# A sandwich block of attention and a mixture of experts on one core: fully unrolled streams, a shorter routing step on VectorE, rows copied by DMA, the residual kept in the output, token tiles combined in pairs

## The edit

The loops of the attention streams are written out as straight code, and the extra semaphore increments after waits (wait_apart) are gone. A unit of routing has 34 counted VectorE steps in the attention stage instead of 63: the inverse square roots of its layer norms are exp(-0.5 ln v) on ScalarE, the softmax is taken after the top 8 with the sums accumulated by the exponentials, and the running counts are added by small matmuls in PSUM (three turns instead of four). The steps stand at other places: the turns at steps 6, 8 and 12 instead of 11, 12, 13 and 16. Rows are replicated into the six copies by a DMA instead of a GpSimd copy; a batch's last two tiles are routed first, and read straight from the accumulator. The residual is written to the output tensor, and the normalised sums are added to it by an accumulating DMA from GpSimd. In the expert stage the units of the last batch start earlier and overlap, and tiles are combined in pairs, with GpSimd's addition of one tile cut in three. (In the expert stage the inverse square roots stay on VectorE.) After the last page, four pairs are summed, with ln and exp on ScalarE.

```diff
-TURNS = (11, 12, 13, 16)
+TURNS = (6, 8, 12)
...
-def wait_apart(eng, sem, value, passed):
-    eng.wait_ge(sem, value)
-    eng.sem_inc(passed, 1)
...
-    STEPS = 63
-    SLOW = ((22, 27), {23: (0, 1), 24: (2, 3), 25: (4, 5), 28: (6, 7), 29: (8, 9), 30: (10, 11)}, 31)
-    FAST = ((22, 30), {23 + n: (n,) for n in range(6)} | {31 + n: (6 + n,) for n in range(6)}, 36)
+    HEAD = ("stats1a", "stats1b", "mean1", "shift1", "res", "stats2a", "stats2b", "mean2", "shift2")
+    TAIL = ("top", "idx", "hit0", "hit1", "chosen", "rsum", "weight", "later", "over0", "over1", "place", "need", "before", "more",
+            "start", "base", "taken", "shift", "room", "laters", "overs", "placed", "here", "picked", "slotf")
+    NEAR = HEAD + TAIL
+    FAR = sum(((name,) if name[:4] != "mean" else (name, "var" + name[4:], "bits" + name[4:], "guess" + name[4:]) + tuple(r + name[4:] for r in
+              ("square_0_", "times_0_", "better_0_", "square_1_", "times_1_", "better_1_", "square_2_", "times_2_", "better_2_")) for name in HEAD), ()) + TAIL
...
-    def unit_load(self, sp, u, b, i):
-        sp.wait_ge(self.packed, u * 9 + 1)
-        sp.dma_start(self.rows[:], self.acc_d[b][:, bass.ds(i * TG, TG)]).then_inc(self.rows_in, DMA)
-        sp.wait_ge(self.x1_out, (u + 1) * DMA)
-        sp.dma_start(self.res[:], self.x_d[b][:, bass.ds(i * TG, TG)]).then_inc(self.rows_in, DMA)
-    def unit_store(self, sp, u, b, i):
-        sp.wait_ge(self.step, u * self.STEPS + 16)
-        sp.dma_start(self.x1_d[b][:, bass.ds(i * TG, TG)], self.res[:]).then_inc(self.x1_out, DMA)
+    def unit_load(self, sp, u, src=None):
+        if u:
+            sp.wait_ge(self.spread, u * TG * DMA)
+        sp.dma_start(self.rows[:], self.acc_d[u // self.units][:, self.tiles_of(u)] if src is None else src).then_inc(self.rows_in, DMA)
+        if u:
+            sp.wait_ge(self.x1_out, u * DMA)
+            sp.wait_ge(self.step, self.after(u - 1, "stats2b"))
+        sp.dma_start(self.res[:], self.x_d[u // self.units][:, self.tiles_of(u)]).then_inc(self.rows_in, DMA)
+    def unit_store(self, sp, u):
+        sp.wait_ge(self.step, self.after(u, "res"))
+        sp.dma_start(self.x1_d[u // self.units][:, self.tiles_of(u)], self.res[:]).then_inc(self.x1_out, DMA)
+    def spread_rows(self, sp, u, t):
+        if t == 0:
+            sp.wait_ge(self.step, self.after(u, "top"))
+        sp.wait_ge(self.sent, (u * 12 + 6 * t + 1) * DMA)
+        src = self.rows[:, t].unsqueeze(1).to_broadcast([P, TOPK, self.D])
+        sp.dma_start(self.copies[:, :, 0:self.D], src).then_inc(self.spread, DMA)
     def pool_start(self, pool):
         pool.wait_ge(self.const_in, 7 * DMA)
-        pool.sem_inc(self.packed, 1)
         pool.dma_start(self.mark_d, self.eid[:]).then_inc(self.sent, DMA)
-    def pool(self, pool, p, u, plan):
-        packs, sends, last = plan
-        if p in packs:
-            t = packs.index(p)
-            wait_apart(pool, self.sent, (u * 12 + 6 * t + 1) * DMA, self.passed)
-            if t == 0:
-                wait_apart(pool, self.step, (u + 1) * self.STEPS, self.passed)
-                pool.tensor_copy(self.slot[:], self.slotf[:]).then_inc(self.packed, 1)
-            pool.tensor_copy(self.copies[:, :, 0:self.D], self.rows[:, t].unsqueeze(1).to_broadcast([P, TOPK, self.D])).then_inc(self.packed, 1)
-            pool.tensor_copy(self.copies[:, :, self.D].bitcast(I32), self.dest[:, t]).then_inc(self.packed, 1)
-            pool.tensor_copy(self.copies[:, :, self.D + 1].bitcast(U32), self.idx[:, t, 0:TOPK]).then_inc(self.packed, 1)
-            pool.tensor_copy(self.copies[:, :, self.D + 2], self.top[:, t, 0:TOPK]).then_inc(self.packed, 1)
-        for n in sends.get(p, ()):
-            if n == 0:
-                wait_apart(pool, self.blank_in, 8 * DMA, self.passed)
-            if n in (0, 6):
-                wait_apart(pool, self.packed, u * 9 + 6 + 4 * (n // 6), self.passed)
-            at = bass.IndirectOffsetOnAxis(ap=self.slot[:, n // 6, n % 6:n % 6 + 1], axis=0)
-            pool.indirect_dma_start(self.xs_d, at, self.copies[:, n % 6], None).then_inc(self.sent, DMA)
-        if p == last:
-            pool.tensor_scalar(self.dest[:], self.dest[:], float(TG * P * TOPK), 0.0, ALU.add, ALU.add).then_inc(self.moved, 1)
-            wait_apart(pool, self.moved, u + 1, self.passed)
-    def act(self, act, p, u):
-        if p in (7, 11):
-            act.wait_ge(self.step, u * self.STEPS + (15 if p == 7 else 31))
-            src = self.rows if p == 7 else self.res
-            for t in range(TG):
-                act.activation(self.rows[:, t], src[:, t], ACT.Identity, bias=self.nb[:, t:t + 1], scale=self.rstd[:, t:t + 1]).then_inc(self.applied, 1)
-        if p == 15:
-            act.wait_ge(self.step, u * self.STEPS + 33)
-            act.activation(self.lg[:], self.lg[:], ACT.Exp).then_inc(self.exp_ok, 1)
+    def pool_slots(self, pool, u):
+        pool.wait_ge(self.step, self.after(u, "slotf"))
+        pool.tensor_copy(self.slot[:], self.slotf[:]).then_inc(self.packed, 1)
+    def pool_words(self, pool, u, t):
+        copies = self.copies
+        if t:
+            pool.wait_ge(self.sent, (u * 12 + 6 + 1) * DMA)
+        pool.tensor_copy(copies[:, :, self.D].bitcast(I32), self.dest[:, t])
+        pool.tensor_copy(copies[:, :, self.D + 1].bitcast(U32), self.idx[:, t, 0:TOPK])
+        pool.tensor_copy(copies[:, :, self.D + 2], self.top[:, t, 0:TOPK]).then_inc(self.packed, 1)
+    def pool_send(self, pool, u, n):
+        if u == 0 and n == 0:
+            pool.wait_ge(self.blank_in, 8 * DMA)
+        if n in (0, 6):
+            pool.wait_ge(self.spread, (u * TG + n // 6 + 1) * DMA)
+            pool.wait_ge(self.packed, u * 3 + 2 + n // 6)
+        at = bass.IndirectOffsetOnAxis(ap=self.slot[:, n // 6, n % 6:n % 6 + 1], axis=0)
+        pool.indirect_dma_start(self.xs_d, at, self.copies[:, n % 6], None).then_inc(self.sent, DMA)
+    def pool_move(self, pool, u):
+        pool.wait_ge(self.packed, u * 3 + 3)
+        by = -TG * P * TOPK if (u + 1) % self.units else (2 * self.tiles - TG) * P * TOPK
+        pool.tensor_scalar(self.dest[:], self.dest[:], float(by), 0.0, ALU.add, ALU.add).then_inc(self.moved, 1)
+        pool.wait_ge(self.moved, u + 1)
+    def act_root(self, act, u, k):
+        act.wait_ge(self.step, self.after(u, f"mean{k}"))
+        if u == 0 and k == 1:
+            act.wait_ge(self.ready, 1)
+        act.activation(self.var[:], self.mv[:, :, 1], ACT.Ln, bias=self.eps[:]).then_inc(self.root, 1)
+        act.wait_ge(self.root, u * 4 + 2 * k - 1)
+        act.activation(self.rstd[:], self.var[:], ACT.Exp, scale=-0.5).then_inc(self.root, 1)
+    def act_apply(self, act, u, k):
+        act.wait_ge(self.step, self.after(u, f"shift{k}"))
+        src = self.rows if k == 1 else self.res
+        for t in range(TG):
+            act.activation(self.rows[:, t], src[:, t], ACT.Identity, bias=self.nb[:, t:t + 1], scale=self.rstd[:, t:t + 1]).then_inc(self.applied, 1)
+    def act_soft(self, act, u):
+        act.wait_ge(self.step, self.after(u, "idx"))
+        act.activation(self.least[:], self.top[:, :, 0], ACT.Identity, scale=-1.0).then_inc(self.soft, 1)
+        act.wait_ge(self.soft, 2 * u + 1)
+        for t in range(TG):
+            act.activation(self.lg[:, t], self.lg[:, t], ACT.Exp, bias=self.least[:, t:t + 1], accum_out=self.sums[:, t:t + 1])
+        for t in range(TG):
+            last = act.activation(self.top[:, t], self.top[:, t], ACT.Exp, bias=self.least[:, t:t + 1])
+        last.then_inc(self.soft, 1)
...
+            pe.wait_ge(self.step, self.after(u, "chosen"))
+            for t in range(TG):
+                p = ps[:, t * E:(t + 1) * E]
+                pe.matmul(p, self.upper[:], self.chosen[:, t], start=True, stop=False)
+                if t:
+                    pe.matmul(p, self.ones[:], self.chosen[:, 0], start=False, stop=False)
+                pe.matmul(p, ident[:], self.count[:], start=False, stop=True)
+            p = ps[:, TG * E:(TG + 1) * E]
+            pe.matmul(p, self.ones[:], self.chosen[:, 0], start=True, stop=False)
+            pe.matmul(p, self.ones[:], self.chosen[:, 1], start=False, stop=False)
+            last = pe.matmul(p, ident[:], self.count[:], start=False, stop=True)
...
-                dve.wait_ge(step, w + 3)
-                dve.tensor_scalar(bits, var.bitcast(I32), 1, None, ALU.logical_shift_right).then_inc(step, 1)
...
-        elif n == 71:
-            dve.wait_ge(step, v + 32)
-            dve.tensor_tensor(lg[:], lg[:], self.over_row(self.mx[:]), ALU.subtract).then_inc(step, 1)
-        elif n == 76:
-            wait_apart(dve, self.exp_ok, u + 1, self.passed)
-            dve.tensor_reduce(self.sums[:], lg[:], AX.X, ALU.add).then_inc(step, 1)
-        elif n == 77:
-            dve.wait_ge(step, v + 34)
-            dve.reciprocal(self.rsum[:], self.sums[:]).then_inc(step, 1)
-        elif n == 78:
-            dve.wait_ge(step, v + 35)
```

(257 more changed lines are left out.)

568 lines of the change are left out of this document (231 added, 337 removed).

## The program it belongs to

```python
def block(x):                                          # x: (4, 1024, 256), float32
    h = _layernorm(x)
    q, k, v = (h @ w + b for w, b in ((w_q, b_q), (w_k, b_k), (w_v, b_v)))      # 16 heads of 128
    weights = softmax(where(causal, q @ k.T / sqrt(128), -1e10))
    x = x + _layernorm((weights @ v) @ w_o + b_o)
    h = _layernorm(x)
    scores = softmax(h @ gate_w.T)                     # 16 experts
    topk_w, topk_idx = top_k(scores, 6)
    y = sum(topk_w[e] * ((silu(h @ w_gate[e].T) * (h @ w_up[e].T)) @ w_down[e].T) for e in topk_idx)
    return x + _layernorm(y)
```

## Where the time went without the edit

| what | value |
|---|---|
| time, median of three runs | 2828.14 us (2822.97 to 2835.24) |
| profiled execution: time, span | 2829.61 us, 2827.7 us |
| instructions | 59075 |
| PE busy | 2498.3 us (88%) |
| PE weight load busy | 2290.1 us (81%) |
| DVE busy | 1898.8 us (67%) |
| ACT busy | 1472.5 us (52%) |
| POOL busy | 1219.6 us (43%) |
| granted TensorE clock, mean | 0.963 |

### Profiler output for the unedited kernel

The page is one execution under the profiler, slowest core; times in us unless marked ns, Lnnn a source line. Parts: engine busy times, 40 slices in busy tenths (PEclk is TensorE's granted clock), DMA queues, the critical chain, the costliest instruction groups (busy, mean ns, idle before and its releaser), DMA issues. The chain is left out here.

```text
span 2827.7 us, 59075 instructions
## 1 busy us (share of the span) xinstructions
PE 2498.3 (88%) x16960; PEld 2290.1 (81%) x16960; DVE 1898.8 (67%) x5343; ACT 1472.5 (52%) x3560; POOL 1219.6 (43%) x1478
## 2 busy tenths in 40 slices
PE   6999999899999988999998989999986998888882
PEld 6999998888888887888887888888876887887872
DVE  5666777676777767777777676777776655464444
ACT  4555555455555545455555455555554664554542
POOL 3333333234444343435253525352535456556553
PEclk9999999999999999999999999999998999999996
DMA  5232220201010102101010111010106445445454
GB/s 204 70 124 68 68 79 5 83 13 54 16 54 25 41 16 95 40 26 46 20 46 20 40 56 47 20 47 20 50 9 183 138 142 176 147 146 172 159 184 164
DMA packets 144429, 220.06 MB, mean 78 GB/s; under 512 B 48352, under 2 KB 105072, under 8 KB 143088
## 3 DMA queue, kind: packets, MB, share of 16 engines
q1 hardware_dynamic: 124112, 161.36, 18.4%
q0 software_dynamic: 20000, 54.86, 5.2%
HBM read 148.73 MB, written 97.12 MB: 87 GB/s over the span
## 5 line engine op out<-in xcount | busy, mean ns | idle before, releaser
L682 POOL TENSOR_SCALAR prob<-prob,rtotal 128x1024 f32<-128x1024 f32 (+7 forms) x512 | 383.0, 748 | 1206.6 <-DVE rtotal L865 1204.5
L914 DVE TENSOR_TENSOR pTl<-ps_t,pTh 128x512 fp32r<-128x512 f32 (+3 forms) x768 | 414.1, 552 | 138.9 <-ACT pTh L790 124.7
L743 ACT ACTIVATE prob<-ps_s,least 128x1024 f32<-128x1024 f32 (+7 forms) x512 | 378.0, 738 | 207.7 <-DVE least L860 206.8
L1052 PE MATMUL ps_t<-ident,prob 128*128 128x128 f32 x2304 | 360.0, 283 | 87.3 <-POOL prob L682 51.3
L860 DVE CUSTOM_DVE_ANT_0 ps_s<-ps_s,mask 128x1024 f32<-128x1024 f32 (+7 forms) x512 | 388.5, 759 | 33.9 <-PE ps_s L1003 29.6
L790 ACT ACTIVATE pTh<-ps_t 128x512 fp32r<-128x512 f32 (+3 forms) x768 | 348.3, 489 | 105.8 <-PE ps_t L1052 105.1
L1052 PEld LDWEIGHTS ps_t<-ident,prob 128*128 128x128 f32 x2304 | 263.7, 144 | 148.8 <-DVE pTl L914 69.3
L1015 PE MATMUL ps_w<-pTh,vh 128*128 128x256 f32 (+1 forms) x1280 | 357.2, 279 | 21.2 <-DVE pTl L914 20.6
L1015 PE MATMUL ps_w<-pTh,vl 128*128 128x256 f32 (+1 forms) x1280 | 361.7, 283 | 0.0
L1015 PE MATMUL ps_w<-pTl,vh 128*128 128x256 f32 (+1 forms) x1280 | 360.6, 282 | 0.0
L1358 POOL DMA_INDIRECT parts<-y,tags x224 | 222.9, 995 | 237.3 <-ACT y L1420 210.4
(11 more groups left out here) (206 smaller groups left out, 6328.7 us busy)
## 6 DMA issues: line engine op xcount, KB each, us to landing
sorted<-in_blank SPq DMA_DIRECT2D x8, 3626.0 KB, 14.4
xs<-sorted SPq DMA_DIRECT2D x224, 128.0 KB
shared<-parts SPq DMA_DIRECT2D x24, 768.0 KB
w_raw<-in_wqk SPq DMA_DIRECT2D x64, 256.0 KB, 3.6
wv_raw<-in_wv SPq DMA_DIRECT2D x32, 256.0 KB, 3.1
wo_raw<-in_wo SPq DMA_DIRECT2D x32, 256.0 KB, 2.8
late<-parts SPq DMA_DIRECT2D x8, 768.0 KB, 11.2
shared<-in_wgu SPq DMA_DIRECT2D x16, 352.0 KB, 3.4
```

The lines of the kernel that those rows point to most:

```text
L682: pool.tensor_scalar(e, e, rtotal[:, r % 4:r % 4 + 1], 1.0, ALU.mult, ALU.mult).then_inc(prob_ok, 1)
L743: act.activation(probs(r, nb * n).rearrange("p (b n) -> p b n", b=nb), ps_s[:, r % 2, 0:nb, 0:n], ACT.Exp, bias=least[:, r % 4:r % 4 + 1], ...
L914: dve.tensor_tensor(lo, src, hi.bitcast(F32), ALU.subtract).then_inc(tr_lo, 1)
L1052: last = pe.transpose(ps_t[:, u % 2, i * P:(i + 1) * P], probs(s, (QT - s) * P)[:, kt * P:(kt + 1) * P], ident[:])
```

## Timing with the edit

New time over old: 0.9498, so faster.

The kernel after takes 2687.2 us (median of four runs, 2686.1 to 2687.8) against 2829.3 us for the kernel before on the same chip; the ratio is 0.9498, 95% interval 0.9476 to 0.9519. That is 142 us less.

The account below looks back on a forecast made before the run. TensorE was taken to set the pace in both stages, with other engines reaching it late. Attention's 82 us and the expert stage's 48 us made 130 us less, 2,698 us, rounded to 2,700 us, range 2,635 to 2,775.

Parts of the forecast that it names:

- Routing makes attention wait: Attention: a routed quad costs at least 10.7 us more than an unrouted one, twelve about 128 us; 82 us come back.
- Fewer VectorE steps pay: Attention: lateness from 63 VectorE steps spread over the routing chain costs 86 us; 29 steps leave, giving back 40 us.
- Half of the wait for scaled probabilities goes: Attention: of TensorE's 35.7 us wait for scaled probabilities, 18 us go as GpSimd loses two row copies a unit.
- The wait before the rank turn goes: Attention: TensorE's 24.1 us wait for the chosen experts goes, since the rank turn now has steps to spare.
- 48 us from the expert stage: Expert stage: GpSimd's additions cut in three shorten TensorE's split-input wait by two thirds; eight row copies go (12 us).
- The tail changes little: Tail, after the expert stage: little change claimed, with no size entered in the sum.
- The way to the other side: Routed quads: ScalarE waits in order for VectorE, GpSimd pays for accumulating transfers; near 2,860 us; chance of slower 0.04.

## Looking back

### Why the time came out near the forecast, with wrong terms that cancel

The main cause of the 142 us is the attention stage, which ends 127.0 us earlier (2014.8 instead of 2141.8 us). More than half of that is not the routing but the form of the code. The kernel before with only its loops written out took 2783.5 us against 2829.5, 46 us less; with the separate semaphore increments after waits dropped as well it took 2754.2 us, 75 us less, and its attention stage ended 68.5 us earlier. The other 58.5 us of the stage come with the shorter and earlier routing and the rest of what changed there; 6.1 us of them lie in the first batch, beside which nothing is routed.

The forecast was 2,700 us, 130 us less than before, in a range of 2,635 to 2,775; the kernel took 2687.2 us. That the total is close is luck: 82 us were forecast for attention and 48 for the expert stage, and measured were 58.5 for what the forecast had in mind in attention, 6.6 in the expert stage, and 68.5 and 8.5 us in two places where it had nothing.

- **Routing makes attention wait: right, but smaller.** A batch's attention runs in four quads, each for four of its heads, and a unit of the batch before is routed beside each. The step read from the turns of the batches' inputs that a routed quad cost at least 10.7 us more than an unrouted one, and gave back 82 us of the 128 in twelve quads. With straight code and no increments, but the old routing, the same bounds give at most 123.7 us for an unrouted quad and 130.9 for a routed one, 7.2 us more; in the kernel after 122.5 and 126.6, 4.1 us more. So about half of what went from the difference was the form of the code. Written out, the two batches inside the nested loop gained 12.9 and 12.0 us, the first batch, in a single loop, only 3.7.
- **Fewer VectorE steps pay, though VectorE is busy for only two thirds of the time: right as far as tested.** The step had priced 29 steps in twelve units at 40 us. With the 24 steps of the two inverse square roots put back on VectorE, ScalarE's ln and exp of them gone and the steps around them up to one step later, the kernel took 26 us more; 33 had been expected by that price. TensorE's waits for scaled probabilities grew from 13.8 to 21.9 us, and 11.7 us of a new wait came at the first routing turn, whose rows were now late. The run doesn't tell the number of steps from the place at which their chain ends.
- **Half of the wait for scaled probabilities goes: right in size, but not for the reason given alone.** It fell from 35.7 to 13.8 us. With the form of the code changed and GpSimd's row copies still there it was already 23.4 us, so more than half of the fall has nothing to do with the copies.
- **The wait before the rank turn goes: right in kind, too small.** It was entered with its listed length, 24.1 us. With the sum of the chosen experts put back just ahead of the turn, TensorE waited 18.6 us in twelve waits, the kernel took 46 us more and attention 42.7. The rest went with the clock: the same matmuls kept TensorE busy for 1950.6 us instead of 1926.4 in attention. Behind the first of these waits the granted clock stood at 0.50 (1.2 of 2.4 GHz) over a 4 us stretch, with 20 matmuls done where the kernel without the wait did 31 at 1.00. TensorE had been busy for 2.45 of the 4 us in which the clock began to fall. The Trainium skill, "TensorE: Matmul & The Clock Gate", Part 1, says of this gate that "the default state is throttled, and activity releases the throttle". The trace agrees, with 0.50 behind the wait and 1.00 again 8 us after it. This cost and that of the steps add up to 72 us, more than the 58.5 that came with the routing; put back one at a time, they aren't shares of one sum. Nor is 46 us what the wait cost in the old routing: with straight code and no increments it was 24.5 us long in all, in twelve waits, and the clock fell behind five of them.
- **Straight code and dropped increments: the missing term, 75 us.** The sum had no entry for them, although they were part of the change. The first batch, beside which nothing is routed, shows it best: it got shorter by 13.9 us, of which written-out loops gave 3.7 and the increments 4.1. What inside the loops costs, the register arithmetic, the jumps or the waits on computed values, was not separated. What the increments cost on each engine wasn't either: 1,972 fewer instructions came with 29 us.
- **48 us from the expert stage: wrong, 6.6 us measured.** That is no more than the stage differs between kernels whose code for it is old, or old but for the increments (641.2, 630.8 and 633.7 us). The mechanism that was named did work: with GpSimd's addition cut in three, VectorE's waits for it fell from 50.1 to 21.7 us and TensorE's wait behind VectorE from 55.2 to 10.8. The gain was taken back by a new chain. SyncE stands up to 20 us before a unit's second spread of rows (the DMA that replicates them into the six copies to be scattered), because that waits for six scattered copies, and up to 21 us for finished parts. Behind these in its program stand the pages' loads, and TensorE's waits for a page's tags, the last words to be loaded of a page, rose from 5.9 to 38.4 us. Moving the spread and some of the loads of parts later cured the tags (4.8 us), but then TensorE waited 43.2 us behind VectorE, which waited for the next unit's residual, at the same 2685.9 us. Only with the spread in between, the next unit's loads right behind it and that unit's first steps later did the stage shorten, to 607.0 us, and the kernel to 2665.0 us. So the looser handover gave back about 22 of the missing 41 us; what holds the rest stays open.
- **"The tail changes little": 8.5 us less.** The chain that ended last (start, length, what) has these pieces after the change:

```profile
2649.38 2.41 DMA parts<-y,tags
...
2651.87 4.07 DMA late<-parts
...
2655.97 0.97 DVE late L1587
...
2672.59 0.15 DVE c_bias L1600
...
2674.33 1.20 POOL out L1417
```

  VectorE's first sum of the last eight tiles starts 6.6 us after the last scatter (11.6 before), its sums run over 16.8 us (23.1 before), and from their end to the end of the span it takes 12.9 us (9.9 before), now with the accumulating transfer. This is read, not tested.
- **The way to the other side**, ScalarE held up by the roots, did not come. Its waits for the two means were 6.1 us in eleven (520 to 1970 us). What GpSimd pays for the accumulating transfers no run separates. In attention the table loads fell from eight to one, of 1.28 us each, as the inverse square roots and the exponentials of the scores now use one set. The Trainium skill, "ScalarE: Activation LUTs", Table sets, names a set that holds exp and ln both. The trace agrees with its single load; what that is worth by itself no run here shows.

### What to carry to other kernels

Price the form of the code too: instruction counts beside unchanged work, and a stage that the algorithmic change doesn't touch, show what loops and extra semaphore instructions cost, here more than half of the gain in attention. A wait of TensorE can cost more than its listed length when the clock falls behind it, so look at the granted clock right behind a wait before entering it in a sum. Before counting a gain from a shorter wait, follow the queue that will end the next one: here a wait for a single buffer early in SyncE's program held back the transfers behind it, and moving it only renamed TensorE's wait.

### What was not expected of the hardware

Twelve TensorE waits of 1.55 us each, in a stream that was otherwise dense, were enough for the granted clock to fall to 0.50 behind eleven of them, and more than doubled what the waits cost (18.6 us of waits, 42.7 us of time in attention). Not every short wait does this: in the kernel after, TensorE waits ten times for 1.0 us for the gate's eviction, and the clock fell behind none of them. 1,972 instructions that only add to a semaphore, spread over the engines, came with 29 us, by estimate 15 ns for each (29 us divided by 1,972).
